# A gated cross-attention block on 8 cores: memsets, clips and evacuations moved to ScalarE, maxima split behind their transpose, differences in four parts, all orders rewritten

## The chip, the cores and the metric

The kernel runs on all 8 cores of one Trainium2 chip. Each core has five engines with queues of their own: TensorE (PE), VectorE (DVE), ScalarE (ACT), GpSimd (POOL) and SyncE (SP), which here only issues transfers. An engine takes its instructions strictly in order, and waits on semaphores that other engines raise. The metric is device time in microseconds of the slowest core, as the median of several executions.

## The reference, cut to what matters

```python
def _layernorm(x): return (x - mean) / sqrt(var + 1e-5)
def block(x, ctx):                          # x, ctx: 32 x 128 x 256, 16 heads of 16
    h = _layernorm(x)
    h = ln1(h + mha(h, h, h, mask_s))       # "A", self attention
    h = ln2(h + mha(h, ctx, ctx, mask_b))   # "B", cross attention
    h = ln3(h + relu(h @ w1 + b1) @ w2 + b2)            # "C", 256 -> 1024 -> 256
    x = x + tanh(g_xattn) * h
    q = act_quant(_layernorm(x))            # "E": rounded to 8 bits by row
    y = act_quant(silu(q @ wq(w_gate)) * (q @ wq(w_up))) # weights rounded to -1, 0, 1
    return x + tanh(g_ffn) * (y @ wq(w_down))
```

`wq` scales a weight by its mean absolute value, rounds it and clips it to [-1, 1]. Softmax takes the row maximum off the scores first.

## The kernel before

Each core has 4 batches of 128 tokens, handled as two groups of two (g = 0, 1; b = 0, 1 within a group; k in stage E). All weights are loaded by every core. The work of a group is cut into named steps: `Ap` and `Bp` (layer norm, transposes T, projections K, Q, V of attention A and B), `smax`, `M`, `scores`, `values`, `O`, `W`, `N` of A and B, then C (T, F, F2, stats, apply) and E (norm, quant, TQ, GU, R, Q2, DN). Steps named `set` prepare weights and masks once.

There is no planner at run time. The table `ORDER` lists, engine by engine, the steps in the order in which that engine issues them (a step has a part on each engine that takes part in it); `BANK` says which of three PSUM banks (`lin_A`, `lin_B`, `lin_C`) a step's product goes to; `FILL` gives steps on PE some dummy matmuls (`occupy`, L678: 128x512 of the identity) to run just ahead of them. A step that uses a bank waits until the one before it there is evacuated.

How one block of attention goes, for 8 heads at a time (`hf`):

- `smax` (PE L802 to L809, DVE L1174): scores with queries on the partitions, four heads in a bank, and DVE's negated row maximum into `nm`. After the fourth, DVE splits the maxima into a high and a low bf16 part (L1182, L1184) in `nm2`.
- `M`: PE turns `nm2` (L820), ACT evacuates it as `mT` (L1019).
- `scores` (PE L834 to L841): scores again, with keys on the partitions, and the maximum added by a product of `mT` with `head_row`. ACT exponentiates twice, to f32 (`e`, L1012) and to f16 (`ehi`, L1014); POOL takes the difference `elo` (L1408, 128x1024).
- `values` (PE L857 to L860) multiply `ehi` and `elo` with the values; DVE divides by the sums (L1193, L1195). `O` turns the result (PE L871, DVE copies it out at L584), `W` projects it (DVE L1205 adds and starts the layer norm, POOL's power at L1399), `N` (DVE L1213, L1221) ends the norm.

Stage C: `F` evacuates through ReLU, the first half on ACT (L580) and the second on DVE (L582); `F2` waits for both halves. Stage E: ACT rounds the input (`quant`, L1030), PE turns it (TQ), `GU` are four products of 512 columns; ACT does the tanh (L1049), DVE the two products (L1288, L1293) and the maxima (`R`, `Q2`); ACT rounds both halves (L1037), PE turns them (DN.0, DN.1), ACT evacuates (L1053), and DN.2 multiplies with the third weight, evacuated by DVE (L1318) and stored.

`set` steps that matter here: `zero` (DVE L1092) clears the lower 64 partitions of the four tiles `stk_Q`, `stk_K`, which `smax` waits for; `rows` splits the biases (DVE L1096, L1097), writes them to memory and reads them back as rows `brows` (SP L633 to L636); `spread` (POOL L1390) copies them for the projections. `abs`, `mean`, `scale`, `clip` round one of three weights of 128x2048: ACT L975 and L979, DVE L1122 and L1123. POOL's constants (L1354 to L1362) end with the clearing of `brows`; PE, DVE and ACT start their work behind the count `N_FIRST`, thus behind that.

## Time and profile before

| | |
|---|---|
| three runs | 185.07, 185.87 (median), 186.68 us |
| profiled execution | 186.81 us, its slowest core spans 185.0 us |
| spans of the 8 cores | 179.9 to 185.0 us, granted TensorE clock 0.979 to 1.000 |
| busy, slowest core | PE 156.4, DVE 125.7, ACT 83.3, POOL 61.0 us |

The profile is of core 3, the slowest. PE's busy time holds the 73 dummy matmuls of `FILL`, which stand where PE would otherwise idle. The first score product of attention A is at 33.1 us, attention B begins at 79 us, stage C of the first group at 106 us; the last product ends at 182.3 us.

### The profile page before, as it was taken

What the parts mean: (1) busy time and instruction counts of PE and PEld (TensorE: products, weight loads), DVE (VectorE), ACT (ScalarE), POOL (GpSimd) and SP (SyncE); (2) the same over time, 40 slices, a digit from 0 to 9 for tenths busy, and PEclk for the clock granted to TensorE, in tenths of its full rate; (3) what the DMA queues carried; (4) which work ended last, traced back from release to release, by engine and by line L of the source; (5) the groups of instructions that cost most, each with busy time, mean ns of one, the idle gap of its engine ahead of it and who ended that gap; (6) DMA issues with size and microseconds to landing.
All of it is one profiled execution on the core that took longest, in us unless ns stands there. A gap on an engine that the chain in (4) does not pass through costs nothing.

```text
span 185.0 us, 3700 instructions; the slowest of 8 cores (179.9 to 185.0 us)
## 1 busy us (share of the span) xinstructions
PE 156.4 (85%) x1435; PEld 118.3 (64%) x1435; DVE 125.7 (68%) x322; ACT 83.3 (45%) x117; POOL 61.0 (33%) x63
## 2 busy tenths in 40 slices
PE   0267999599799899699897599999999999986783
PEld 0035877368688677477765389889869778842341
DVE  0734386974375878477898952998479887789561
ACT  1413152209665439477851355423632543343561
POOL 7515600004444518743620542845341111011000
PEclk9999999969999999999999999999999999999798
DMA  5636895273249802890019200000000000100001
GB/s 132 186 79 264 127 128 202 57 113 93 76 154 164 367 9 58 250 147 5 0 47 204 94 4 2 4 0 4 0 0 4 0 0 0 34 0 22 6 0 57
DMA packets 8025, 14.29 MB, mean 77 GB/s; under 512 B 1456, under 2 KB 6214, under 8 KB 7369
## 3 DMA queue, kind: packets, MB, share of 16 engines
q1 hardware_dynamic: 7398, 13.92, 30.7%
q10 hardware_dynamic: 611, 0.15, 0.5%
q8 instruction: 11, 0.18, 0.4%
q14 instruction: 5, 0.04, 0.1%
HBM read 9.34 MB, written 0.54 MB: 53 GB/s over the span
## 4 chain that ended last, share of the span: by engine, by line
PE 60%; issue 13%; DVE 12%; ACT 8%; POOL 5%; POOLq 0%; DVEq 0%; ACTq 0%
PE lin_C L701 12%; PE lin_A L701 7%; PE lin_B L701 7%; PE smax L809 3%; PE st L841 3%; PE st L839 3%; ACT ehi L1014 2%; ACT e L1012 2%; PE smax L805 2%; PE lin_B L909 2%; PE lin_A L678 2%; PE smax L802 1%; PE lin_A L909 1%; PE st L834 1%; POOL brows L1362 1%
## 5 line engine op out<-in xcount | busy, mean ns | idle before, releaser
L1408 POOL TENSOR_TENSOR elo<-e,ehi 128x1024 f16<-128x1024 f32 x16 | 34.1, 2129 | 49.1 <-ACT ehi L1014 48.9
L1399 POOL TENSOR_TENSOR lrs<-lve,neghalf 128x1 f32<-128x1 f32 (+1 forms) x18 | 11.4, 634 | 50.6 <-DVE lve L1144 50.4
L839 PE MATMUL st<-stk_Q,stk_K 128*128 128x128 f16 x128 | 16.9, 219 | 0.5 <-ACT ehi L1014 0.5
L1174 DVE TENSOR_REDUCE nm_A<-smax 128x4 f32<-128x512 f32 x16 | 10.6, 687 | 5.4 <-PE smax L809 5.4
L809 PEld LDWEIGHTS smax<-stk_K,stk_Q 128*128 128x128 f16 x128 | 10.4, 102 | 5.1 <-issue 0.8
L1012 ACT ACTIVATE e<-st,xcol 128x1024 f32<-128x1024 f32 x8 | 8.9, 1114 | 10.0 <-PE st L841 10.0
L839 PEld LDWEIGHTS st<-stk_Q,stk_K 128*128 128x128 f16 x128 | 12.5, 98 | 1.2 <-ACT ehi L1014 0.6
L809 PE MATMUL smax<-stk_K,stk_Q 128*128 128x128 f16 x128 | 13.1, 228 | 0.0
L1174 DVE TENSOR_REDUCE nm_B<-smax 128x4 f32<-128x512 f32 x16 | 10.4, 682 | 3.8 <-PE smax L809 3.7
L1012 ACT ACTIVATE e<-st 128x1024 f32<-128x1024 f32 x8 | 8.2, 1025 | 9.2 <-PE st L841 9.2
L678 PE MATMUL lin_B<-identb 128*128 128x512 bf16 x21 | 6.5, 403 | 5.9 <-POOL brows L1362 5.1
L857 PE MATMUL av<-vhi_all,ehi 128*128 128x17 f16 x128 | 11.1, 171 | 0.0
L860 PE MATMUL av<-vhi_all,elo 128*128 128x17 f16 x128 | 11.1, 170 | 0.0
L857 PEld LDWEIGHTS av<-vhi_all,ehi 128*128 128x128 f16 x128 | 10.3, 96 | 0.5
L860 PEld LDWEIGHTS av<-vhi_all,elo 128*128 128x128 f16 x128 | 10.0, 96 | 0.0
L701 PE MATMUL lin_C<-hT_C,w 128*128 128x128 f32 x64 | 9.3, 288 | 0.0
L701 PE MATMUL lin_B<-hT_C,w 128*128 128x128 f32 x64 | 9.3, 288 | 0.0
L802 PE MATMUL smax<-mask_add,ident_huge 128*128 128x512 bf16 x16 | 6.8, 426 | 2.5 <-DVE nm_A L1174 2.5
L1014 ACT ACTIVATE ehi<-st,xcol 128x1024 f16<-128x1024 f32 x8 | 8.9, 1108 | 0.0
L841 PE MATMUL st<-mT_A,head_row 128*128 128x128 bf16 x64 | 8.9, 219 | 0.0
L701 PEld LDWEIGHTS lin_B<-hT_C,w 128*128 128x128 f32 x64 | 8.4, 192 | 0.2
L701 PEld LDWEIGHTS lin_C<-hT_C,w 128*128 128x128 f32 x64 | 8.4, 192 | 0.2
(277 smaller groups left out, 435.0 us busy)
## 6 DMA issues: line engine op xcount, KB each, us to landing
w<-in_ff_w SPq DMA_DIRECT2D x2, 1024.0 KB, 6.7
late<-in_pairs SPq DMA_DIRECT2D x2, 512.0 KB, 5.7
stk_Q<-qk_AQ SPq DMA_DIRECT2D x8, 128.0 KB, 3.7
stk_K<-qk_AK SPq DMA_DIRECT2D x8, 128.0 KB, 4.4
...
```

Of the source, the lines that this page charges most:

```text
L678: eng.matmul(bank, identb[:, :], identb[:, :].unsqueeze(1).to_broadcast([P, 4, P]), start=True, stop=True)
L701: mm = eng.matmul(dst, lhs(k), rhs(k), start=(start and k == 0), stop=(end and k == n_k - 1))
L809: mm = eng.matmul(bank[:, i * P:(i + 1) * P], stk[g, "Q"][:, h, tok], stk[g, "K"][:, h, tok], start=False, stop=True, skip_group_check=True)
L839: eng.matmul(dst, stk[st_.g, "K"][:, h, tok], stk[st_.g, "Q"][:, h, tok], start=(s == "B"), stop=False, skip_group_check=True)
L841: mm = eng.matmul(dst, head_row[:, h, :], mT[s][:, b, :], start=False, stop=True, skip_group_check=True)
L857: eng.matmul(dst, high_e, vhi[s][st_.g][:, b, h, :], start=True, stop=False, skip_group_check=True)
L860: mm = eng.matmul(dst, low_e, vhi[s][st_.g][:, b, h, :], start=False, stop=True, skip_group_check=True)
L1012: eng.activation(e32[:, (n - 1) % 2, :], st[:, :], ACT.Exp, scale=SCORE, bias=mask)
L1014: eng.activation(ehi[:, (n - 1) % NE, :], st[:, :], ACT.Exp, scale=SCORE, bias=mask).then_inc(st_drained, 1)
L1174: eng.tensor_reduce(nm[s][:, b, 4 * part:4 * part + 4], smax[(turn - 1) % 2][:, :].rearrange("p (h k) -> p h k", h=4), AX_X, ALU.max, nega ...
L1399: eng.tensor_tensor(lrs[n][:, a:b], lve[n][:, a:b], neghalf[:, 0:b - a], ALU.pow).then_inc(ln_rstd[n], 1)
L1408: eng.tensor_tensor(elo[:, (k - 1) % NE, :], e32[:, (k - 1) % 2, :], ehi[:, (k - 1) % NE, :], ALU.subtract).then_inc(elo_ready, 1)
```

## The change

- Clearing the lower halves of `stk` goes from DVE to ACT (a copy of a zero block of `ident`). A clip is one instruction of DVE (to [-1, 1] around MAGIC, in f32) and then one of ACT (takes MAGIC off, writes bf16) instead of two of DVE; the first transpose of stage C waits for all three (`u_ternary`).
- `O` and the second half of `F` are evacuated by ACT.
- `nm` itself is transposed, in f32; ACT writes the high part into rows 0 to 15 of `mT`, DVE the low part into rows 32 to 47.
- `elo` is made in four parts of 256 columns; `values` wait for a part per two heads.
- `quant` is DVE's, and the second half of Q2's rounding too. F2 and DN.2 wait for their halves one after the other.
- `brows` is cleared after the start count (7 instead of 8), and through f32.
- `ORDER`, `BANK` and `FILL` are rewritten: 44 dummy matmuls instead of 73.

The tables' rows are left out below but for one of `FILL`.

```diff
+EPARTS = 4
 EVACUATES = {
-    "T": "ACT", "O": "DVE", "F0": "ACT", "F1": "DVE",
+    "T": "ACT", "O": "ACT", "F0": "ACT", "F1": "ACT",
 }
 
 
...
 FILL = """
-    0:Ap.T=2 1:Ap.T=4 0:Bp.K=3 1:Ap.Q=1 0:A.M.0=1 0:set.mean.0=2 0:A.values.1.0=1 1:Bp.K=1
...
+    0:A.smax.0.0=1 0:A.M.0=4 0:A.smax.1.3=1 0:A.values.0.0=3 0:A.O.1=3 1:A.smax.1.0=1
...
-        N_FIRST = 8
-        N_CONST = N_FIRST + 3
+        N_FIRST = 7
+        N_CONST = N_FIRST + 4
...
-                    eng.wait_ge(u_const, N_FIRST)
+                    eng.wait_ge(u_const, N_FIRST + 1)
...
                         eng.wait_ge(u_late, 3)
+                        eng.wait_ge(u_ternary, 3)
...
-                eng.wait_ge(max_ready[s], G * st_.g + b + 1)
-                eng.transpose(bank[:, :].bitcast(BF16)[:, 0:P], nm2[s][:, b, :], identb[:, :]).then_inc(fill, 1)
+                eng.wait_ge(smax_drained, count("smax", st_.g, (s, "smax", b, 3)))
+                eng.transpose(bank[0:NH, 0:P], nm[s][:, b, :], ident[:, :]).then_inc(fill, 1)
...
-                eng.wait_ge(elo_ready, n)
                 for i in range(8):
+                    if i % (8 // EPARTS) == 0:
+                        eng.wait_ge(elo_ready, (n - 1) * EPARTS + i // (8 // EPARTS) + 1)
                     h = 8 * hf + i
                     dst = av[:, h * VA:h * VA + VA]
                     high_e, low_e = ehi[:, (n - 1) % NE, i * P:(i + 1) * P], elo[:, (n - 1) % NE, i * P:(i + 1) * P]
...
-                    for j2 in range(2):
-                        eng.wait_ge(*st_.read(("C", "F", k, j2)))
+                    eng.wait_ge(*st_.read(("C", "F", k, 0)))
-                    mm = products(bank[:, 0:D], lambda c: fT[:, k, c, :],
-                                  lambda c: w2[:, c, :], FC, start=False)
+                    products(bank[:, 0:D], lambda c: fT[:, k, c, :], lambda c: w2[:, c, :], FC // 2, start=False, end=False)
+                    eng.wait_ge(*st_.read(("C", "F", k, 1)))
+                    mm = products(bank[:, 0:D], lambda c: fT[:, k, FC // 2 + c, :], lambda c: w2[:, FC // 2 + c, :], FC // 2,
+                                  start=False)
                 if kind == "GU":
...
-                    eng.wait_ge(*st_.read(("E", "DN", k, 1)))
+                    eng.wait_ge(*st_.read(("E", "DN", k, 0)))
                     for f in range(FC):
+                        if f == FC // 2:
+                            eng.wait_ge(*st_.read(("E", "DN", k, 1)))
                         mm = eng.matmul(bank[:, 0:D], q2T[:, f, :], wdT[:, f, :], start=(f == 0), stop=(f == FC - 1))
                 mm.then_inc(fill, 1)
...
+                elif what == "zero":
+                    eng.activation(stk[n // 2, "QK"[n % 2]][QROWS:P, :, :].rearrange("p h n -> p (h n)").bitcast(F32).rearrange(
+                        "p (r c) -> p r c", c=QROWS), ident[QROWS:P, 0:QROWS].unsqueeze(1).to_broadcast(
+                        [P - QROWS, NH * T // (2 * QROWS), QROWS]), ACT.Copy).then_inc(u_zero, 1)
...
+                elif what == "clip":
+                    eng.wait_ge(u_clip, n + 1)
+                    eng.activation(ternary[n], raw[10 + n], ACT.Copy, bias=-MAGIC).then_inc(u_ternary, 1)
...
-                    eng.activation(mT[s][:, b, :], bank[:, :].bitcast(BF16)[:, 0:P], ACT.Copy).then_inc(drain, 1)
+                    if g == 0 and b == 0:
+                        eng.wait_ge(u_heads, N_HEADS)
+                    eng.activation(mT[s][0:NH, b, :], bank[0:NH, 0:P], ACT.Copy).then_inc(max_hi[s], 1)
...
-                if name == "quant":
-
-                    eng.wait_ge(ln_out[4], G * g + k + 1)
-                    eng.activation(q1m[:, k, :], h4[:, k, :], ACT.Identity, scale=c1[:, k:k + 1],
-                                   bias=magic_col[:, 0:1]).then_inc(q_ready, 1)
...
-                    for h in range(2):
-                        wait(eng, *(st_.full(("E", "DN", k - 1, h)) if k else st_.full(("E", "DN", G - 1, h), back=1)))
-                        eng.activation(q2m[:, h * 512:(h + 1) * 512], z2[:, h * 512:(h + 1) * 512], ACT.Identity,
-                                       scale=s2[:, 0:1], bias=magic_col[:, 0:1]).then_inc(q2_ready, 1)
+                    wait(eng, *(st_.full(("E", "DN", k - 1, 0)) if k else st_.full(("E", "DN", G - 1, 0), back=1)))
+                    eng.activation(q2m[:, 0:512], z2[:, 0:512], ACT.Identity,
+                                   scale=s2[:, 0:1], bias=magic_col[:, 0:1]).then_inc(q2_ready[0], 1)
...
-                elif what == "zero":
-                    eng.memset(stk[n // 2, "QK"[n % 2]][QROWS:P, :, :].rearrange("p h n -> p (h n)").bitcast(F32),
-                               0.0).then_inc(u_zero, 1)
...
                     eng.wait_ge(u_tq, n + 1)
-                    setup(eng.tensor_scalar(raw[10 + n], raw[10 + n], MAGIC, 1.0, ALU.subtract, ALU.min), u_clip, 2 * n + 1)
-                    eng.tensor_scalar(ternary[n], raw[10 + n], -1.0, None, ALU.max).then_inc(u_clip, 1)
+                    eng.tensor_scalar(raw[10 + n], raw[10 + n], MAGIC - 1.0, MAGIC + 1.0, ALU.max, ALU.min).then_inc(u_clip, 1)
                 elif what == "scales":
                     eng.wait_ge(u_act, 2)
...
                                       ALU.max, negate=True).then_inc(smax_drained, 1)
-                    if part < 3:
-                        return
-
-                    eng.wait_ge(smax_drained, count("smax", g, st_.step))
-                    if g == 0 and b == 0:
-                        eng.wait_ge(u_heads, N_HEADS)
-                    eng.tensor_copy(nm2[s][:, b, 0:NH], nm[s][:, b, :]).then_inc(max_hi[s], 1)
+                elif what == "M":
+                    bank, fill, drain, before, after = st_.job()
                     eng.wait_ge(max_hi[s], G * g + b + 1)
-                    eng.tensor_tensor(nm2[s][:, b, NH:2 * NH], nm[s][:, b, :], nm2[s][:, b, 0:NH],
-                                      ALU.subtract).then_inc(max_ready[s], 1)
+                    eng.tensor_tensor(mT[s][LO:MROWS, b, :], bank[0:NH, 0:P], mT[s][0:NH, b, :],
+                                      ALU.subtract).then_inc(drain, 1)
                 elif what == "values":
 
                     if part == 0:
...
+                    eng.wait_ge(ln_out[4], v)
+                    eng.tensor_scalar(q1m[:, k, :], h4[:, k, :], c1[:, k:k + 1], MAGIC, ALU.mult, ALU.add).then_inc(q_ready, 1)
...
+                    eng.wait_ge(scale2, v)
+                    wait(eng, *(st_.full(("E", "DN", k - 1, 1)) if k else st_.full(("E", "DN", G - 1, 1), back=1)))
+                    eng.tensor_scalar(q2m[:, 512:1024], z2[:, 512:1024], s2[:, 0:1], MAGIC, ALU.mult, ALU.add).then_inc(q2_ready[1], 1)
...
-            const(eng.memset(brows[:, :], 0.0))
...
+                    const(eng.memset(brows[:, :].bitcast(F32), 0.0))
...
-                    eng.tensor_tensor(elo[:, (k - 1) % NE, :], e32[:, (k - 1) % 2, :], ehi[:, (k - 1) % NE, :],
-                                      ALU.subtract).then_inc(elo_ready, 1)
+                    for q in range(EPARTS):
+                        at = slice(q * 1024 // EPARTS, (q + 1) * 1024 // EPARTS)
+                        eng.tensor_tensor(elo[:, (k - 1) % NE, at], e32[:, (k - 1) % 2, at], ehi[:, (k - 1) % NE, at],
+                                          ALU.subtract).then_inc(elo_ready, 1)
```

Three places show how instructions move. First, VectorE between the masks and the first split of maxima (`nm_A` gets the maxima, `qk_BK`, `vlo_B` are low parts of the projections for attention B). Rows that follow each other with the same form are one row with a count. Before:

```order
L1092 MEMSET stk_K 64x2048
L1160 SCALAR_TENSOR_TENSOR qk_BK<-lin_A,qk_BK 128x512
L1152 SCALAR_TENSOR_TENSOR vlo_B<-lin_C,vhi_all 128x512
L1092 MEMSET stk_Q 64x2048
L1092 MEMSET stk_K 64x2048
L1174 TENSOR_REDUCE nm_A<-smax 128x4
L1160 SCALAR_TENSOR_TENSOR qk_AQ<-lin_C,qk_AQ 128x512
L1174 TENSOR_REDUCE nm_A<-smax 128x4 x3
L1182 CAST nm_A<-nm_A 128x16
L1184 TENSOR_TENSOR nm_A<-nm_A 128x16
```

Now, the same stretch of VectorE:

```order
L1105 COPY w_BQ<-late 128x256
L1105 COPY w_BK<-late 128x256
L1178 TENSOR_REDUCE nm_A<-smax 128x4 x4
L1183 TENSOR_TENSOR mT_A<-lin_C,mT_A 16x128
L1164 SCALAR_TENSOR_TENSOR qk_AK<-lin_A,qk_AK 128x512
L1178 TENSOR_REDUCE nm_A<-smax 128x4 x3
```

Three of the four memsets stood here; the low parts of `Bp.K` and `Bp.V` and the products that they follow on PE (eight matmuls of `w_BVO`, four of `w_BK` with biases) now come behind the first `scores`. ACT's memsets stand one before `w.1`, one before the second group's first transpose is evacuated, and two before the second group's K.

Second, VectorE from the second clip to the first layer norm of attention B (`wuT`, `wdT` are rounded weights, `mw` the mean, `res_B` the projected rows). Before:

```order
L1122 TENSOR_SCALAR late<-late 128x2048
L1123 TENSOR_SCALAR wuT<-late 128x2048
L1160 SCALAR_TENSOR_TENSOR qk_BQ<-lin_B,qk_BQ 128x512
L1174 TENSOR_REDUCE nm_B<-smax1 128x4
L1182 CAST nm2_B<-nm_B 128x16
L1184 TENSOR_TENSOR nm2_B<-nm_B,nm2_B 128x16
L1193 RECIPROCAL rsum<-av 128x16
L1195 TENSOR_TENSOR o_B<-av,rsum 128x256
L584 COPY oT_B<-lin_B 128x256
L1122 TENSOR_SCALAR late<-late 128x2048
L1123 TENSOR_SCALAR wdT<-late 128x2048
L1205 TENSOR_TENSOR res_B<-lin_C,h10 128x256
```

Now, VectorE from the same clip on:

```order
L1127 TENSOR_SCALAR late<-late 128x2048
L1121 TENSOR_SCALAR mw<-lin_A 128x1
L1123 RECIPROCAL sw<-mw 128x1
L1124 MEMSET carrier 1x1
L1178 TENSOR_REDUCE nm_B<-smax0 128x4
L1178 TENSOR_REDUCE nm_B<-smax1 128x4
L1183 TENSOR_TENSOR mT_B<-lin_B,mT_B 16x128
L1164 SCALAR_TENSOR_TENSOR qk_BQ<-lin_C,qk_BQ 128x512
L1192 RECIPROCAL rsum<-av 128x16
L1194 TENSOR_TENSOR o_B<-av,rsum 128x256
L1127 TENSOR_SCALAR late<-late 128x2048
L1204 TENSOR_TENSOR res_B<-lin_A,h10 128x256
```

The second halves of the clips and the copy of `O` are gone, the mean's small steps stand behind the clip, and behind these rows five maxima of the second group now precede the norm `h2` (before, they followed it).

Third, the tail. VectorE from the last but one scale `s2` (row L1311, now L1312), before:

```order
L1311 TENSOR_SCALAR s2<-r2,kap 128x1
L1312 TENSOR_SCALAR od<-t2,kd 128x1
L1288 SCALAR_TENSOR_TENSOR late<-late,lin_B 128x512
L1293 TENSOR_TENSOR late<-late,lin_C 128x512
L1288 SCALAR_TENSOR_TENSOR late<-tanhg1,lin_A 128x512
L1297 TENSOR_REDUCE am2<-late 128x1
L1300 TENSOR_SCALAR ta<-am2,kap 128x1
L1293 TENSOR_TENSOR late<-late,lin_A 128x512
L1304 TENSOR_REDUCE am2<-late 128x1
L1307 SCALAR_TENSOR_TENSOR t2<-am2,kap,ta 128x1
L1309 RECIPROCAL r2<-t2 128x1
L1311 TENSOR_SCALAR s2<-r2,kap 128x1
```

Now, VectorE behind the same scale:

```order
L1316 TENSOR_SCALAR od<-t2,kd 128x1
L1289 SCALAR_TENSOR_TENSOR late<-late,lin_B 128x512
L1294 TENSOR_TENSOR late<-late,lin_A 128x512
L1298 TENSOR_REDUCE am2<-late 128x1
L1301 TENSOR_SCALAR ta<-am2,kap 128x1
L1322 SCALAR_TENSOR_TENSOR late<-lin_C,od,late 128x256
L1289 SCALAR_TENSOR_TENSOR late<-tanhg1,lin_A 128x512
L1294 TENSOR_TENSOR late<-late,lin_B 128x512
L1305 TENSOR_REDUCE am2<-late 128x1
L1308 SCALAR_TENSOR_TENSOR t2<-am2,kap,ta 128x1
L1310 RECIPROCAL r2<-t2 128x1
L1312 TENSOR_SCALAR s2<-r2,kap 128x1
```

The maximum of the first half stands ahead of the wait for the second tanh, and so does a store's last step. On PE around the last `F2` (eight products of `w2`), before:

```order
L713 MATMUL lin_A<-brows,level 128x256
L701 MATMUL lin_A<-w2,late 128x256 x8
L678 MATMUL lin_C<-identb 128x512 x3
L909 MATMUL lin_C<-wgT,q1T 128x512 x2
L909 MATMUL lin_B<-wuT,q1T 128x512 x2
L678 MATMUL lin_B<-identb 128x512 x2
L915 MATMUL lin_B<-ident,late 128x128 x4
L909 MATMUL lin_A<-wuT,q1T 128x512 x2
L678 MATMUL lin_C<-identb 128x512
```

Now, PE around the same `F2`:

```order
L912 MATMUL lin_A<-wgT,q1T 128x512 x2
L713 MATMUL lin_C<-brows,level 128x256
L701 MATMUL lin_C<-w2,late 128x256 x8
L912 MATMUL lin_B<-wuT,q1T 128x512 x2
L678 MATMUL lin_A<-identb 128x512 x2
L918 MATMUL lin_A<-ident,late 128x128 x4
L750 MATMUL lin_B<-ident,late 128x128 x2
L678 MATMUL lin_C<-identb 128x512
```

Behind it came seven products of GU (L909), six of the groups of four transposes (L915), one pair of TQ's and three of DN.2 (L919); now nine (L912), eight (L918), two pairs and four (L924), so that two of GU, two groups, one pair and one DN.2 have moved from ahead of `F2` to behind it.

## Rows read from the trace of the kernel before

**Rows 1.** Page of the slowest core: busy us, share of the span, instructions.

```profile
PE 156.4 (85%) x1435; PEld 118.3 (64%) x1435; DVE 125.7 (68%) x322; ACT 83.3 (45%) x117; POOL 61.0 (33%) x63
```

**Rows 2.** Stages of 10 us: PE, PEld, DVE, ACT, POOL busy (count), clock, DMA share, GB/s.

```profile
30.00:40.00 10.00, 7.46 (x45) 4.56 (x44) 8.51 (x12) 1.32 (x4) 0.00 (x0) 0.86 0.39 94
...
90.00:100.00 10.00, 7.98 (x86) 5.58 (x85) 9.11 (x16) 4.94 (x6) 2.13 (x1) 1.00 0.41 67
...
100.00:110.00 10.00, 7.92 (x82) 6.07 (x82) 8.56 (x18) 4.51 (x5) 3.69 (x3) 1.00 0.24 94
...
150.00:160.00 10.00, 10.00 (x76) 8.20 (x75) 7.71 (x25) 3.97 (x8) 1.31 (x2) 1.00 0.03 9
...
170.00:180.00 10.00, 7.89 (x36) 3.88 (x36) 6.63 (x17) 5.45 (x9) 0.00 (x0) 0.83 0.04 13
```

**Rows 3.** Timeline, start: start us, us, engine, line, op, out<-in [idle before <-releaser].

```profile
2.62 2.45 POOL L1362 MEMSET brows<- 128x2816 f16 x1
...
5.10 0.41 DVE L1096 TENSOR_SCALAR e<-e 22x128 f16<-22x128 f32 x1 [5.10 <-POOL brows L1362]
...
13.08 1.88 POOL L1390 COPY brows_qk<-brows 128x1024 f16<-128x1024 f16 x1 [4.94 <-DMA brows<-brow]
```

**Rows 4.** SyncE's waits (us, times, longest); x, us from issue to landing.

```profile
SPq L635 <- DMA brow<-e: 3.1, 1, 3.1
...
DMA to landing us min/median/max: 3.5/5.3/7.0
```

**Rows 5.** Timeline, VectorE: a memset before the first maxima, and their split.

```profile
26.79 1.76 DVE L1092 MEMSET stk_K<- 64x2048 f32 x1 [0.48 <-issue]
...
39.03 0.17 DVE L1182 CAST nm_A<-nm_A 128x16 bf16<-128x16 f32 x1
```

**Rows 6.** Chain of waits: start us, us, what (products, dummies, transposes, DN.2).

```profile
23.29 1.73 PE lin_C L701 x8
...
66.22 0.43 PE smax L678 x2
...
150.35 0.44 PE lin_B L915 x4
...
178.24 0.93 PE lin_C L919 x8
```

**Rows 7.** Timeline, cross attention of the first group: POOL and VectorE.

```profile
91.49 2.13 POOL L1408 TENSOR_TENSOR elo<-e,ehi 128x1024 f16<-128x1024 f32 x1 [1.51 <-ACT ehi L1014]
...
92.08 2.63 DVE L1122 TENSOR_SCALAR late<-late 128x2048 f32<-128x2048 f32 x1
...
99.14 1.22 DVE L1122 TENSOR_SCALAR late<-late 128x2048 f32<-128x2048 f32 x1
...
103.56 2.13 POOL L1408 TENSOR_TENSOR elo<-e,ehi 128x1024 f16<-128x1024 f32 x1
...
103.56 2.41 DVE L1221 SCALAR_TENSOR_TENSOR h<-res_B,lrs,ln_all 128x256 f32<-128x256 f32 x1
```

**Rows 8.** Groups by line: busy us, mean ns | idle before.

```profile
L975 ACT ACTIVATE wgT<-late 128x2048 bf16<-128x2048 f32 x1 | 1.9, 1912 | 0.0
...
L1123 DVE TENSOR_SCALAR wuT<-late 128x2048 bf16<-128x2048 f32 x1 | 1.2, 1226 | 0.0
...
L1221 DVE SCALAR_TENSOR_TENSOR h<-res_A,lrs,ln_all 128x256 f32<-128x256 f32 x4 | 1.9, 485 | 1.1 <-POOL lrs L1399 1.0
...
L1012 ACT ACTIVATE e<-st 128x1024 f32<-128x1024 f32 x8 | 8.2, 1025 | 9.2 <-PE st L841 9.2
```

**Rows 9.** Timeline, POOL: two additions of 256 elements.

```profile
116.81 1.42 POOL L1428 TENSOR_TENSOR x<-x,ln_all 128x256 f32<-128x256 f32 x2
```

**Rows 10.** Timeline, the tail: the last two scales on VectorE, the last product.

```profile
171.04 0.21 DVE L1311 TENSOR_SCALAR s<-r,kap 128x1 f32<-128x1 f32 x1
...
178.06 0.21 DVE L1311 TENSOR_SCALAR s<-r,kap 128x1 f32<-128x1 f32 x1
...
181.29 1.05 PE L919 MATMUL lin_B<-wdT,q2T 128*128 128x256 bf16 x8 [0.32 <-ACT q2T L1053]
```

163 lines of the change are left out of this document (81 added, 82 removed).

## The prediction

> **What bounds the kernel now.** I read the page's busy times first, then the stages of 10 us, then the chain of waits, and last the timelines of the stretches in which TensorE idles. TensorE is the fullest engine [rows 1], so for each stretch the question is whether it is short of time or kept waiting. At 150 to 160 us it has not a moment free [rows 2]; there only less work ahead of an item makes that item earlier. At 30 to 40 and at 90 to 110 us it lacks 2.5 and 4.1 us of 10 and 20, while VectorE is 8.51, 9.11 and 8.56 busy [rows 2]: there VectorE sets the pace, and its time counts. Part of TensorE's busy time is no work: 73 dummy matmuls at 0.215 us each, two in 0.43 [rows 6], 15.7 us in all, stand where the program expects a wait. At the start and in the tail the path is latency: a chain through small transfers and POOL first, a chain VectorE, ScalarE, TensorE, VectorE last.
>
> **The change, part by part.** The sum is made against the profiled execution, 186.81 us; the median of the runs, 185.87, lies 0.94 below it.
>
> (a) Start. The clearing of `brows` takes 2.45 us on POOL, and VectorE's split of the biases starts the moment it ends, at 5.10 [rows 3]. From there on all hangs on that split: write, read back, the copy of `brows_qk` at 13.08, and TensorE's first bias product behind that [rows 3]. With the count at 7 the split can start at 2.6 if the biases are there. Their landing has no row; between 0 (they land only at 5.10) and 2.45 us are to be had. The nearest row is the write that SyncE waits 3.1 us for [rows 4]: issued at 0.73, the biases would be there near 3.8, and I take **1.3 us**. SyncE now does this round trip ahead of the load of x for the second group, which so starts near 8.9 instead of 2.1 us, and the loads behind it stay where they are. x lands 3.5 to 7.0 us after its issue [rows 4], at 12.4 to 15.9; its statistics now stand on VectorE ahead of the first low part of Q, due near 16.7. At the late end it holds that up by some 0.4 us; I take nothing.
>
> (b) First maxima. Between 26.79 and 39.03 VectorE does three memsets of 1.76 us each with waits of 0.4 to 0.5 ahead of them [rows 5], and the first maxima, for which TensorE waits, stand behind. The fourth memset stood earlier, under no one's wait. Removed from VectorE are 6.6 us with the waits, and the two low parts of `Bp.K` and `Bp.V` move behind; a low part and a copy come in. But eight products of `Bp.V`, 1.73 us [rows 6], and as much for `Bp.K`, are TensorE's work that is now owed later, 3.6 us. Of about 7 us gained on VectorE some 3.5 are left. ScalarE pays: four copies of 2048 columns, nearest row 1.91 us each [rows 8]. It is idle enough for them, 1.32 us busy at 30 to 40 [rows 2], but one stands ahead of the evacuation that the second group's Q waits for, and two ahead of its K: if that cover is gone, TensorE waits up to 1.9 us. I take half of it off: **2.5 us**, with ends of 0 and 7.
>
> (c) Attention A, 40 to 80 us. 13 dummy matmuls instead of 14, TensorE full. The split of the maxima loses two small instructions of VectorE at 0.17 [rows 5] and gets one more handover between engines; the copies of `O` leave VectorE. I take **0**, with ends of 2 us either way, since ScalarE, which makes the exponentials, gets the `O`s and clips into its queue.
>
> (d) Attention B of the first group, 79 to 110 us. On VectorE two second halves of clips go, 1.23 us each [rows 8]. And there are blocked instructions: the clip at 92.08 takes 2.63 where the next takes 1.22, and the norm at 103.56 takes 2.41 us where its mean elsewhere is 0.485; both end when POOL's difference of 2.13 us, begun at 91.49 and 103.56, has ended or just after [rows 7, 8]. The difference in four parts lets VectorE in between two parts, so at most about a quarter of that block stays: of 1.41 and 1.93 some 2.5 us go. With the copy of an `O` VectorE gains 5.4 us in a stage where it sets the pace, and five maxima of the second group, at which nothing in the first waits, are now ahead of the norm and must be taken off where TensorE needs that norm. What TensorE can win is its idle 4.1 us [rows 2] and the 13 dummies at 0.215 [rows 6] in this stretch, 6.9 us. I take **4.5**, ends 1.5 and 6.9. The new wait of stage C's first transpose for ScalarE's last clip (1.9 us behind VectorE's part) holds TensorE's whole queue; VectorE's maxima and the norm stand between and cover it. Without them it would cost its 1.9.
>
> The Trainium skill, Advanced Engine Details and Errata, Mode Summary, says that GpSimd's instructions and VectorE's two-port ones block each other. The two rows above agree with it. By that alone POOL, busy longer in the four parts, could block as much in total as before, and (d) would be about 2 instead of 4.5 us; this is taken up in the third rival.
>
> (e) Tail. Around the last F2 two products of GU (four matmuls of 512 columns, 0.86), two groups of transposes (0.44 each), a DN.2 (0.93) and a TQ (about 0.2) move from ahead of it to behind [rows 6], 2.9 us of TensorE's time in a stretch where TensorE is full [rows 2]. Behind it VectorE's way from one scale to the last takes 7.0 us, 171.04 to 178.06 [rows 10]; with the maximum of the first half ahead of the tanh's wait, and the fourth product no longer in the third's bank, about 5.8. Against that VectorE gets the rounding of `quant` and of half of Q2, some 0.5 us each, into its queue. From the last scale on, ScalarE's two evacuations stay in line, but half of the last product, 1.05 us [rows 10], is done by then: 0.6. Sum 2.9 + 1.2 - 1.0 + 0.6 = 3.7; since TensorE there has waits that may take the place of these, **3.3 us**, ends 1 and 4.
>
> (f) Costs. POOL's parts: two additions of 256 columns take 1.42 [rows 9], so four parts 2.84 instead of 2.13 [rows 7], 16 times: POOL gets 11 us more, between nothing (0.53 a part) and that. The values' last quarter comes 0.7 us later, the first 1.4 earlier, and TensorE takes other work in between. I take **-0.5 us**, ends 0 and -3.
>
> The Trainium skill, GPSIMD Engine Reference, section 3.1, gives about 2.6 cycles per element for such an operation, an estimate of 0.55 us for 256 columns at its 1.2 GHz: by that the parts cost next to nothing, and (f) would be 0.
>
> Sum: 1.3 + 2.5 + 0 + 4.5 + 3.3 - 0.5 = 11.1; 186.81 - 11.1 = 175.7, and by the median **174.8 us**. Not all ends come together; this case's own range is 170.5 to 179.5.
>
> **The rivals.**
>
> 1. TensorE is the bound in the middle too: what VectorE gains in (b) and (d) is filled by work that TensorE has to do anyway. For: it is 85% busy [rows 1], and full at 150 to 160 [rows 2]. Against: idle time at 30 to 40 and 90 to 110, and 13 dummies in (d) alone, lie in the stretches that change. Left are (a) and (e): 186.81 - 4.6 - 0.94 = **181.3 us**.
>
> 2. More: the terms near their upper ends, with 2.4, 4.5, 6.5 and 4 us for (a), (b), (d) and (e), no cost: 17.4 off, **168.5 us**.
>
> 3. Nothing: the biases land late, ScalarE's memsets eat (b), POOL's longer occupation blocks VectorE as much as before and (d) is 2, the tail gives 1, and (f) costs 2: about **185 us**. For: POOL does get longer.
>
> 4. Slower: ScalarE's queue. Eight evacuations of `O` now stand in it between the exponentials. An `O` waits for the values, these for POOL, and the exponentials queued behind it wait too, though their scores are ready. An exponential pair takes 2 x 1.025 us [rows 8]; if each `O` holds the pair behind it by as much as a pair lasts, 8 x 2.05 = 16.4 us are lost, 5.3 more than the 11.1 gained: **191 us**. It decides from 1.4 us per `O` on. Against: ScalarE waited 9.2 us for the scores ahead of the eight exponentials of attention A [rows 8], so it has slack to spend there.
>
> **How the numbers follow.** Forecast 0.61, first rival 0.13, second 0.07, third 0.10, fourth 0.09. The forecast is that of the likeliest case. The range goes from 169.5, which takes in about half of the second rival, to 183, which takes in the first; outside are the third and the fourth with 0.19 together, which leaves the likeliest case nearly whole. A measurement of this kernel tells 1% from no change. Faster by over 1%: 0.61 + 0.13 + 0.07 = 0.81; within 1%: 0.10; slower: 0.09.
>
> **What would show it.** (a): the split of the biases starts near 3.8 and `brows_qk` near 11.8. (b): the maxima of the first batch done near 33 us (39.03 before [rows 5], less (a) and some 5 of VectorE's 7) and no memset on VectorE. (d): no norm of VectorE longer than 1 us, and TensorE idle for less than 2 us between the second clip and the first F. (e): less than 20 us from the end of the last F2 to the last product. (f): parts of 0.5 to 0.7 us. Wrong it would be if ScalarE shows idle time ahead of an `O` with scores ready behind it, if TensorE's granted clock falls below that of before (0.86 at 30 to 40 and 0.83 at 170 to 180 us [rows 2]) because fewer dummies keep it busy, or if new waits stand where the dummies were.

## The result and the profile after

The changed kernel takes **175.65 us** (median of 4 runs, 174.98 to 175.92), the kernel before 185.66 (4 runs, 185.07 to 186.68). The ratio is 0.9466, 95% interval 0.9423 to 0.9508: 10 us faster. The forecast was 174.8. The sum lands where it was put, but several of its steps missed, and that the misses cancel is luck; most of what follows is about that.

The page of the slowest core after, busy us by engine, answers to [rows 1]:

```profile
PE 146.8 (85%) x1406; PEld 114.0 (66%) x1406; DVE 108.4 (62%) x303; ACT 95.3 (55%) x128; POOL 65.2 (38%) x111
```

VectorE has lost 17 us, ScalarE has gained 12 and GpSimd 4. TensorE has lost 9.6: 29 dummies fewer are 6.2 of it, and most of the rest goes with the clock, since core 2 of before, at full clock, is 153.0 busy with the same program. Its share is the same. The stages of that core (core 7), with the columns of [rows 2]:

```profile
30.00:40.00 10.00, 9.64 (x92) 6.52 (x90) 7.30 (x15) 4.93 (x8) 1.61 (x3) 1.00 0.73 160
90.00:100.00 10.00, 9.14 (x125) 6.43 (x123) 6.74 (x17) 9.49 (x9) 6.06 (x11) 1.00 0.59 159
100.00:110.00 10.00, 10.00 (x124) 9.40 (x122) 5.24 (x15) 5.99 (x9) 5.76 (x10) 1.00 0.01 3
150.00:160.00 10.00, 8.27 (x46) 4.25 (x45) 9.46 (x32) 4.86 (x10) 1.14 (x2) 1.00 0.05 16
```

At 30 to 40 TensorE works 9.64 instead of 7.46 us, and at 90 to 110 it idles 0.9 instead of 4.1. The shortage has moved behind the last F2, to 150 to 160, where VectorE is 9.46 busy. And the clock column reads 1.00 at 30 to 40, where [rows 2] read 0.86.

**Which core to compare.** The time is that of the slowest core, and the cores of one execution lie up to 5.1 us apart, as much as the largest parts of the change. Spans and mean granted clocks of two cores each, before and after:

```profile
core 2: 179.9 us, clock 1.000
core 3: 185.0 us, clock 0.979
```

```profile
core 2: 172.0 us, clock 0.999
core 7: 173.5 us, clock 0.997
```

All rows ahead of the prediction come from core 3 of before. Core 2 runs the same program at full clock and is 5.1 us shorter. It is the fair partner for a core of after, and the four stretches of the sum can be read from it. The first product of attention A's and of attention B's maxima on TensorE, core 2 before:

```profile
30.05 0.38 PE L802 MATMUL smax<-mask_add,ident_huge 128*128 128x512 bf16 x1
...
75.17 0.38 PE L805 MATMUL smax<-xrow,huge_row 128*128 128x512 bf16 x1
```

and core 2 after:

```profile
29.01 0.38 PE L803 MATMUL smax<-mask_add,ident_huge 128*128 128x512 bf16 x1
...
71.48 0.38 PE L806 MATMUL smax<-xrow,huge_row 128*128 128x512 bf16 x1
```

VectorE's evacuations of the third and the last F2, the last two scales and the last output, core 2 before:

```profile
145.34 0.42 DVE L1231 TENSOR_TENSOR late<-lin_C,h 128x256 f32<-128x256 f32 x1
...
158.13 0.42 DVE L1231 TENSOR_TENSOR late<-lin_A,h 128x256 f32<-128x256 f32 x1 [0.23 <-PE lin_A L701]
...
167.17 0.21 DVE L1311 TENSOR_SCALAR s<-r,kap 128x1 f32<-128x1 f32 x1
172.97 0.21 DVE L1311 TENSOR_SCALAR s<-r,kap 128x1 f32<-128x1 f32 x1
...
177.28 0.48 DVE L1318 SCALAR_TENSOR_TENSOR late<-lin_B,od,x 128x256 f32<-128x256 f32 x1 [2.68 <-PE lin_B L919]
```

and core 2 after:

```profile
138.36 0.41 DVE L1230 TENSOR_TENSOR late<-lin_A,h 128x256 f32<-128x256 f32 x1
146.91 0.42 DVE L1230 TENSOR_TENSOR late<-lin_C,h 128x256 f32<-128x256 f32 x1 [0.37 <-PE lin_C L701]
...
159.33 0.21 DVE L1312 TENSOR_SCALAR s<-r,kap 128x1 f32<-128x1 f32 x1
...
165.73 0.21 DVE L1312 TENSOR_SCALAR s<-r,kap 128x1 f32<-128x1 f32 x1
...
169.42 0.48 DVE L1322 SCALAR_TENSOR_TENSOR late<-lin_C,od,x 128x256 f32<-128x256 f32 x1 [2.44 <-PE lin_C L924]
```

From these rows, beside the prediction's terms:

| stretch, core 2 | before | after | gain | taken |
|---|---|---|---|---|
| start to first product of A's maxima | 30.05 | 29.01 | 1.04 | (a) 1.3 |
| to first product of B's maxima | 45.12 | 42.47 | 2.65 | (b)+(c) 2.5 |
| to the evacuation of the third F2 | 70.17 | 66.88 | 3.29 | (d)+(f) 4.0 |
| to the last output | 31.94 | 31.06 | 0.88 | (e) 3.3 |
| sum | | | 7.86 | 11.1 |

The slowest cores' last product ends at 182.34 [rows 10: 181.29 + 1.05] before and 170.79 after, 11.55 apart. The 3.7 us that 7.86 leaves over belong to no part of the sum: core 3 of before reached the first maxima at 33.10, 3.05 behind core 2, and lost 2.05 more on the way at its lower clock; core 7 of after was 1.40 behind core 2 and lost nothing more.

Over more executions the picture is the same. Before, 29 executions: 52 cores at a mean clock of 0.995 or more have a mean span of 180.59 us, 81 cores at 0.974 to 0.985 one of 183.34, and the 99 others 182.1. After, 4 executions: 28 of 32 cores at 0.995 or more, 172.0, and none below 0.99. So 8.6 us is the gain at full clock, and a lower clock goes with a span 2.8 longer. The slowest core of before is one at 0.979 or less in 21 of the 29 executions and never one at full clock. Of the 10.0 us between the medians, 1.4 are left to this.

Some executions of any kernel here run disturbed; they are left out of all medians and means, so four of the labels below rest on two or three.

### The profile page after: what moved, and what is told of

Same layout as the page of the kernel before. It is cut to its first block, busy times and chain, and to the rows that moved or that the text cites. A ratio compares the mean times of both kernels' runs of the same rounds, so it can differ in the third digit from the quotient of the medians.

```text
span 173.5 us, 3698 instructions; the slowest of 8 cores (171.3 to 173.5 us)
## 1 busy us (share of the span) xinstructions
PE 146.8 (85%) x1406; PEld 114.0 (66%) x1406; DVE 108.4 (62%) x303; ACT 95.3 (55%) x128; POOL 65.2 (38%) x111
## 4 chain that ended last, share of the span: by engine, by line
PE 52%; issue 15%; POOL 14%; DVE 11%; ACT 6%; POOLq 0%; DVEq 0%; ACTq 0%
PE lin_C L701 12%; PE lin_A L701 10%; POOL elo L1414 7%; PE lin_B L701 6%; PE smax L810 2%; PE st L840 2%; PE st L842 2%; POOL lrs L1403 2%; DVE late L1294 2%; PE smax L803 1%; PE lin_A L912 1%; PE smax L806 1%; DVE am L1305 1%; ACT late L991 1%; PE st L835 1%
## 5 line engine op out<-in xcount | busy, mean ns | idle before, releaser
L1414 POOL TENSOR_TENSOR elo<-e,ehi 128x256 f16<-128x256 f32 x64 | 42.1, 689 | 45.6 <-ACT ehi L1026 45.6
L1403 POOL TENSOR_TENSOR lrs<-lve,neghalf 128x1 f32<-128x1 f32 (+1 forms) x18 | 10.7, 596 | 38.2 <-DVE lve L1148 38.0
L810 PEld LDWEIGHTS smax<-stk_K,stk_Q 128*128 128x128 f16 x128 | 9.8, 98 | 4.7
L810 PE MATMUL smax<-stk_K,stk_Q 128*128 128x128 f16 x128 | 12.4, 219 | 0.0
L862 PE MATMUL av<-vhi_all,elo 128*128 128x17 f16 x128 | 11.1, 170 | 0.0
L745 PE MATMUL lin_C<-ident,h 128*128 128x128 f32 x16 | 3.0, 317 | 8.8 <-DVE h L1335 7.7
L745 PEld LDWEIGHTS lin_C<-ident,h 128*128 128x128 f32 x16 | 2.0, 160 | 9.5 <-issue 9.5
```

Of the source, the lines that this page charges most:

```text
L745: mm = eng.transpose(bank[:, at:at + P], src[:, b, c * P:(c + 1) * P], ident[:, :])
L810: mm = eng.matmul(bank[:, i * P:(i + 1) * P], stk[g, "Q"][:, h, tok], stk[g, "K"][:, h, tok], start=False, stop=True, skip_group_check=True)
L862: mm = eng.matmul(dst, low_e, vhi[s][st_.g][:, b, h, :], start=False, stop=True, skip_group_check=True)
L1403: eng.tensor_tensor(lrs[n][:, a:b], lve[n][:, a:b], neghalf[:, 0:b - a], ALU.pow).then_inc(ln_rstd[n], 1)
L1414: eng.tensor_tensor(elo[:, (k - 1) % NE, at], e32[:, (k - 1) % 2, at], ehi[:, (k - 1) % NE, at], ALU.subtract).then_inc(elo_ready, 1)
```

## The experiments

Each runs on all cores. "Stretch" is the time from the first product of A's maxima to the end of the last product on one core (after, core 2: 140.36; before, core 2: 147.19), which leaves the spread of the start out.

| label | us, median | ratio to before, 95% | mean clock | stretch (core) |
|---|---|---|---|---|
| changed kernel | 175.65 | 0.9466 (0.9423 to 0.9508) | 0.998 | 140.36 (2) |
| s1_start | 186.04 | 1.0006 (0.9966 to 1.0047) | 0.989 | 147.22 (2) |
| s2_parts1 | 174.50 | 0.9401 (0.9341 to 0.9461) | 0.999 | 140.53 (2) |
| s3_zero | 182.19 | 0.9799 (0.9716 to 0.9883) | 0.981 | 145.85 (2) |
| s4_nofill | 176.92 | 0.9528 (0.9461 to 0.9596) | 0.971 | 142.25 (3) |
| t1_tail | 175.20 | 0.9427 (0.9367 to 0.9488) | 0.998 | 140.91 (2) |
| t2_quant | 178.21 | 0.9584 (0.9526 to 0.9641) | 0.998 | 143.65 (4) |
| t3_o | 181.30 | 0.9754 (0.9684 to 0.9824) | 0.996 | 146.41 (3) |
| t4_before_nofill | 187.46 (2 runs) | none | 0.940 | |
| u1_clip | 175.62 | 0.9436 (0.9384 to 0.9488) | 1.000 | 141.38 (2) |
| u2_split | 176.79 | 0.9495 (0.9458 to 0.9531) | 0.999 | 142.59 (2) |
| u3_two | 182.24 (2 runs) | 0.9791 (0.9738 to 0.9845) | 0.998 | 145.47 (2) |
| v_best | 174.84 | 0.9393 (0.9362 to 0.9425) | 0.999 | 140.73 (2) |

**The start alone, on the kernel before.**

```diff
-        N_FIRST = 8
-        N_CONST = N_FIRST + 3
+        N_FIRST = 7
+        N_CONST = N_FIRST + 4
-            const(eng.memset(brows[:, :], 0.0))
+                    const(eng.memset(brows[:, :].bitcast(F32), 0.0))   # now behind the seventh constant
-        0:set.load.x 0:set.rows ...
+        0:set.rows 0:set.load.x ...
```

> The kernel before with part (a) alone: the clearing of brows behind the first seven constants on POOL, and SyncE's round trip of the biases ahead of the load of x for the second group. By the prediction's term: 1.3 us off, 184.4 us, ratio 0.993. By the two traces, in which brows_qk is copied 1.0 us earlier (12.07 instead of 13.08): 184.7. If the start is hidden behind other waits: 185.7, ratio 1.000. If the slowest core's fallen clock is decided at the start: more than 2 us off, 183.5 or less.

Time 1.0006: nothing that this measurement can show. The cores say a little more: those at full clock have a mean span of 179.9 instead of 180.6, and core 2 reaches the first maxima at 28.98 instead of 30.05, with the same stretch behind. So (a) is worth 0.7 to 1.1 us on a core, and less than the clock's scatter in the time.

**The difference in one instruction again, in the changed kernel.**

```diff
-EPARTS = 4
+EPARTS = 1
```

> The changed kernel with POOL's difference in one instruction per unit again. By the prediction ((d) owes 2.5 us to the parts through VectorE's block, (f) costs 0.5): 2.0 slower, 177.6 us, and instructions of VectorE of over 2 us are back at 80 to 110 us. If the parts cost more than they give (16 x 0.43 us of POOL, on whose work the values wait): same or faster, 174.5 to 175.7.

It is not slower: 174.50, every one of its four runs (174.26 to 174.85) below every run of the changed kernel. So it is not the four parts that bring what (d) expects of them. One long instruction of VectorE did come back, a norm that takes 0.48 in the changed kernel:

```profile
108.39 1.89 DVE L1212 SCALAR_TENSOR_TENSOR res_B<-res_B,lmv,ln_all 128x256 f32<-128x256 f32 x1
```

but TensorE has no wait for it, and the stretch differs by 0.17. The norm that was blocked at 103.56 before [rows 7] takes 0.48 in this run too: in the new order it does not meet the difference. The parts have a cost of their own; four of them on GpSimd, changed kernel, core 2:

```profile
86.97 2.55 POOL L1414 TENSOR_TENSOR elo<-e,ehi 128x256 f16<-128x256 f32 x4 [4.08 <-ACT ehi L1026]
```

2.55 us against 2.13 for one piece [rows 7]. The mean span of all cores falls by 0.4 without them, the time by 1.1.

**The memsets back on VectorE, in the changed kernel.**

```diff
 ACT:  -0:set.zero.0 ... -0:set.zero.1 ... -0:set.zero.2 -0:set.zero.3
 DVE:  0:Ap.N +0:set.zero.0 ... 0:set.mask +0:set.zero.1 0:set.w.4 0:set.w.5 +0:set.zero.2 +0:set.zero.3 0:A.smax.0.0
-      eng.activation(stk[...], ident[...].to_broadcast(...), ACT.Copy)
+      eng.memset(stk[...], 0.0)
```

> The changed kernel with the four memsets back on VectorE, where they stood before relative to their neighbours, and none on ScalarE. By the prediction's term (b): 2.5 slower, 178.2 us, first exponential about 2.5 later. By the trace of after, where the first batch's maxima come 5.3 us earlier but TensorE owes 3.7 and ScalarE's memset lies on the chain at 20.4: 1.0 slower, 176.6. If TensorE is the bound there: 175.7, unchanged. If VectorE's four times 1.76 us count in full: up to 7 slower, 182.

6.5 us slower, near the end that counts VectorE's time in full. The stretch is 5.5 longer, all of it ahead of B's first maxima (47.94 us from A's first product to B's instead of 42.47), and the clock falls on every core. A stage of core 2:

```profile
30.00:40.00 10.00, 5.91 (x48) 3.81 (x49) 7.68 (x10) 0.46 (x2) 0.00 (x0) 0.66 0.46 131
```

TensorE works 5.91 of 10 us, where it works 9.63 in the changed kernel; VectorE's last two memsets stand at 29.41 and 31.55. The mean granted clock of the stretch is 0.66, and 0.66 or 0.67 on all eight cores, against 1.00 in the changed kernel: part of it runs at the lower of the two levels, 1.2 instead of 2.4 GHz. How much of the 5.5 is the clock's and how much the wait's is not separated. The reading of the two traces (1.0 us) was wrong.

**The eight copies of O back on VectorE, in the changed kernel.**

```diff
-    "T": "ACT", "O": "ACT", ...
+    "T": "ACT", "O": "DVE", ...
 DVE:  0:A.values.0.1 0:Bp.V +0:A.O.0 ...  1:A.values.1.1 1:A.N.0 0:B.smax.1.0 +1:A.O.1 0:set.mean.1 ...   (and six more)
```

> The changed kernel with the eight copies of O back on VectorE, placed as TensorE's order asks for them. By the prediction ((c) 0, within (d) one copy relieves VectorE): 0 to 0.5 slower, 175.7 to 176.2. If ScalarE is the pacer now at 80 to 100 us (8.77 and 9.49 of 10 busy) and the O's hold its exponentials: 1 to 2 faster, 174. If taking them off VectorE is where the unpredicted 3 us of attention A came from: 2 to 3 slower, 178.

5.7 us slower, stretch 6.05 longer; no theory had so much. TensorE's products W now wait for the copy; the two longest waits, core 3:

```profile
56.30 0.27 PE L686 MATMUL lin_C<-brows,level 128*128 128x256 f16 x1 [1.36 <-DVE oT_A L557]
...
83.41 0.28 PE L686 MATMUL lin_C<-brows,level 128*128 128x256 f16 x1 [1.53 <-DVE oT_A L557]
```

The copy itself takes 0.41 us. On VectorE it stands in line behind maxima and low parts; ScalarE is idle ahead of four of the eight in the changed kernel (core 2) and takes these as soon as they are there. At the place of the second wait TensorE waits 0.37 us there (core 3). What was moved is not 0.4 us of work but a place in a queue. B's first maxima come 1.7 us later than in the changed kernel (73.34 against 71.48, start 0.18 later), and the other 4.4 of the stretch are lost behind them.

**The clips' second half back on VectorE, in the changed kernel.**

```diff
-   eng.tensor_scalar(raw, raw, MAGIC - 1.0, MAGIC + 1.0, ALU.max, ALU.min)   # then ScalarE: copy, bias -MAGIC
+   eng.tensor_scalar(raw, raw, MAGIC, 1.0, ALU.subtract, ALU.min)
+   eng.tensor_scalar(ternary, raw, -1.0, None, ALU.max)
```

> The changed kernel with both halves of the three clips on VectorE again (a second instruction of 1.23 us each there, none on ScalarE). By the prediction's (d), which counts 2.46 us of VectorE for two of them in a stage where VectorE sets the pace: 1.5 to 2.5 slower, 177.5. If ScalarE is the pacer at 80 to 100 us: it loses three instructions of 1.9 us and the time falls by 1, 174.6. If a clip is nothing anyone waits for (the O's carry the gain): same, 175.3 to 176.

175.62, the same; the stretch is 1.02 longer, the mean span 0.6. One of the three clips shows, ahead of the last two maxima of a batch:

```profile
88.73 0.27 PE L810 MATMUL lin_B<-ident,nm_B 128*16 128x128 f32 x1 [0.99 <-DVE nm_B L1165]
```

**The maxima split ahead of the transpose again, in the changed kernel** (ScalarE then copies both parts, and VectorE's steps `M` are gone).

```diff
-   eng.transpose(bank[0:NH, 0:P], nm[s][:, b, :], ident)
+   eng.tensor_copy(nm2[s][:, b, 0:NH], nm[s][:, b, :])
+   eng.tensor_tensor(nm2[s][:, b, NH:2 * NH], nm[s][:, b, :], nm2[s][:, b, 0:NH], ALU.subtract)
+   eng.transpose(bank.bitcast(BF16)[:, 0:P], nm2[s][:, b, :], identb)
```

> The changed kernel with the split of the maxima ahead of the transpose again (a cast and a difference of 0.17 us on VectorE per batch, one copy on ScalarE, no difference behind it). By the prediction (c) that is 0 on balance: 175.3 to 176. If the handover ScalarE, VectorE, TensorE behind the transpose (0.27 and 0.28 us with waits of 0.5 us around them) costs 0.5 per batch: 8 x 0.5 less where exposed, 172 to 174. If the two small instructions counted double in blocks by POOL (1.44 us for the cast at 115.94 before): 1 to 2 slower, 177.

1.1 us slower, stretch 2.2 longer, all but 0.06 of it behind B's first maxima. Two of its splits on core 2, VectorE's difference and TensorE's wait for it:

```profile
87.51 0.62 DVE L1171 TENSOR_TENSOR nm_B<-nm_B 128x16 bf16<-128x16 f32 x1
...
99.40 0.59 DVE L1171 TENSOR_TENSOR nm_B<-nm_B 128x16 bf16<-128x16 f32 x1
```

```profile
88.28 0.22 PE L807 MATMUL lin_B<-identb,nm_B 128*128 128x128 bf16 x1 [0.60 <-DVE nm_B L1171]
...
100.14 0.22 PE L807 MATMUL lin_B<-identb,nm_B 128*128 128x128 bf16 x1 [1.21 <-DVE nm_B L1171]
```

TensorE waits here 0.60 and 1.21 us for two instructions of 0.17 each at best. They stand between the last maximum and the transpose, and beside them GpSimd is at its parts (from 87.44 and from 97.41, 2.56 us each). Over the whole run TensorE waits four times for the split, 2.84 us together; in the changed kernel it waits twice for the low part behind the transpose, 0.54 and 0.56. That fits the third theory by sign and size, but no run takes GpSimd's share apart from that of the place in the chain.

**quant and Q2 back on ScalarE, in the changed kernel.**

```diff
-   eng.tensor_scalar(q1m, h4, c1, MAGIC, ALU.mult, ALU.add)                 # VectorE
+   eng.activation(q1m, h4, ACT.Identity, scale=c1, bias=magic_col)          # ScalarE, ahead of E.TQ
-   eng.tensor_scalar(q2m[:, 512:1024], z2[:, 512:1024], s2, MAGIC, ...)     # VectorE
+   eng.activation(q2m[:, 512:1024], z2[:, 512:1024], ACT.Identity, scale=s2, bias=magic_col)
```

> The changed kernel with the rounding of quant and both halves of Q2 on ScalarE, as before. The prediction charged 1.0 us for having them on VectorE: 1.0 faster, 174.6. If VectorE's sum of work bounds the tail, five instructions fewer (2 x 0.35, 3 x 0.49): 1.5 to 2.0 faster, 174. If the last Q2's two halves in line on ScalarE (0.81 each) cost what the split had won: 0.5 slower, 176.1.

2.6 us slower, stretch 3.3 longer, 2.4 of it behind the evacuation of the last F2. TensorE's transposes of the quantised row wait twice, core 4:

```profile
149.89 0.41 PE L739 MATMUL lin_B<-ident,late 128*128 128x128 f32 x2 [1.26 <-ACT late L1032]
...
160.31 0.41 PE L739 MATMUL lin_C<-ident,late 128*128 128x128 f32 x2 [1.26 <-ACT late L1032]
```

From the last F2's evacuation to the first of the two scales it takes 14.04 us (147.37 to 161.41) instead of 12.42, from scale to scale 6.94 instead of 6.40. VectorE has the row in hand when its factor is ready; ScalarE must be told, gets it behind another evacuation and is slower (0.59 against 0.35).

**VectorE's order behind the last F2, in the changed kernel.**

```diff
-        1:C.F2.1 0:E.GU.1.3 0:E.Q2.1 1:C.stats.1 0:E.DN.0.2 1:E.GU.0.0 1:C.apply.1
+        1:C.F2.1 1:C.stats.1 0:E.GU.1.3 0:E.Q2.1 1:C.apply.1 0:E.DN.0.2 1:E.GU.0.0
```

> The changed kernel with two steps moved on VectorE alone: the statistics of the last F2 directly behind its evacuation, ahead of 0:E.GU.1.3 and 0:E.Q2.1, and the step behind them (C.apply) ahead of the output 0:E.DN.0.2. If VectorE's order is what made the tail 2.0 us longer than predicted (last F2 to the statistics 3.2 us): 1.5 to 2.5 faster, 173.5. If it is VectorE's sum of work behind the last F2 (19 us nearly without a gap): same, 175.3 to 176. If 0:E.DN.0.1 and its values wait for the Q2 put behind: slower by 0.5 to 1.

Same: 175.20 with overlapping intervals, and the stretch is 0.55 longer. The order of these steps is not what fills the tail. That it is VectorE's sum of work is not shown either: t2_quant takes four instructions, 1.8 us, off VectorE behind the last F2, and the tail gets longer.

**No dummies, in the changed kernel and in the kernel before.**

```diff
-FILL = {item(word.split("=")[0]): int(word.split("=")[1]) for word in FILL.split()}
+FILL = {}
```

> The changed kernel with none of its 44 dummy matmuls (9.5 us of TensorE's busy time). If they only fill waits and now and then stand in the way: 174.5 to 175.7 us, clock 0.99 to 1.00 as now. If they are what keeps the clock up: granted clock under 0.97 in several stretches, and 2 to 5 us slower, 178 to 181.

> The kernel before with none of its 73 dummy matmuls (15.7 us of TensorE's busy time). If they keep the clock: the mean granted clock falls from 0.988 to 0.96 or lower and the time grows by 1 to 3 us, to 187 to 189, as the changed kernel's did by 1.3. If the dummies were in the way of work: 1 to 3 faster, 183 to 185.

Both get slower, by 1.3 and by about 1.5 us, and both lose clock, 0.998 to 0.971 and 0.988 to 0.940. The second figure is weak: the four executions of t4_before_nofill lie between 186.50 and 190.08, at much the same clock (0.936 to 0.942). The stage that fell in the slowest core of the first (core 5):

```profile
90.00:100.00 10.00, 7.63 (x106) 6.31 (x104) 5.52 (x15) 8.57 (x9) 4.96 (x9) 0.83 0.68 159
```

So dummies do hold the clock in both kernels. That the lost time is the clock's is not shown: this core, the slowest of its execution, has the highest mean clock of the eight, 0.990. And the number of dummies cannot be what lifted the clock by the change, as there are fewer; the next run lifts it with the dummies of before.

**Two parts alone on the kernel before: memsets and O's on ScalarE.**

```diff
-    "T": "ACT", "O": "DVE", ...
+    "T": "ACT", "O": "ACT", ...
 ACT:  +0:set.zero.0 ... 0:Ap.V +0:set.zero.1 ... 1:Ap.Q +0:set.zero.2 +0:set.zero.3 ... 1:A.scores.0.0 +0:A.O.0 ...   (and seven more O)
```

> The kernel before with two parts of the change alone: the four memsets and the eight copies of O on ScalarE, the orders of TensorE, POOL and SyncE untouched. If these two parts carry the gain wherever they stand (undone in the changed kernel they cost 7.0 and 5.7): 7 to 10 off, 176 to 179. If they need the new order of TensorE, in which Bp.K and Bp.V stand behind the first maxima and two more products behind the O's: 2 to 4 off, 182 to 184. The prediction's own terms for the two, (b) with half of ScalarE's cover and 0: 2.5 to 4.5 off, 181.5 to 183.5.

182.24 in two runs (another came to 185.03), ratio 0.979: 3 to 4 us off, within the prediction's own range for the two and far from the 12 that undoing them costs. On core 2 only 1.7 of the stretch goes. The rest goes with the clock, which is 0.998 with the same 73 dummies as before. The stage of [rows 2], here core 2:

```profile
30.00:40.00 10.00, 8.38 (x79) 5.78 (x77) 7.05 (x14) 8.24 (x8) 1.12 (x1) 1.00 0.71 105
```

TensorE works 8.38 instead of 7.1 to 7.5 us there, and the clock stays up.

**A version from the two harmless edits**: one difference per unit, and the tail's order of t1_tail.

> The changed kernel with the difference in one instruction per unit and with VectorE's tail in the order statistics, C.apply, output. Alone they gave 174.5 and 175.2 against 175.65. If both count: 174.0. If the first alone counts: 174.5; if neither is more than noise: 175.2 to 176.

174.84, ratio 0.9393 (0.9362 to 0.9425). It is no better than the difference in one instruction alone (174.50). Both lie about 1 us under the changed kernel; their intervals overlap with its own, so this is likely and not shown.

## Why the prediction was right, and where it was not

The forecast of 174.8 holds against 175.65, and none of the rivals (181.3, 168.5, 185, 191) came about. But the sum got there with a term missing, (e) nearly four times too large, and (d) near its size with its shares wrong. That these cancel was luck.

**(a), 1.3 taken.** On core 7 of after the split of the biases started at 3.36 (3.8 forecast), released by the landing of the biases, and `brows_qk` was copied at 12.07 (11.8). Against core 3 of before that is 1.74 and 1.01 earlier: the write and read back took longer, which ate 0.7. Core 2 gained 1.04 at its first maxima. Right on a core; in the time of eight cores not to be measured.

**(b) and (c), 2.5 and 0.** Together 2.65 at full clock. The signs of (b) came: the first batch's maxima are done at 33.74 on core 7 (near 33 forecast), and VectorE has no such memset. Undone alone, the memsets cost 5.5 ahead of B's first maxima, 2.8 more than (b) and (c) gained together, so the new order without that part would be 2.8 behind the old one there (47.94 against 45.12, with the clock at 0.66 for a stretch). That this is the owed work of `Bp.K` and `Bp.V`, as (b) has it, is not shown. (c) as its own 0 does not hold: the O's are worth 1.7 up to B's maxima. The split of the maxima is worth 0.06 there, as forecast, but 2.2 behind, where it was not counted. The step that failed is the price of an instruction by its duration: 0.17 and 0.4 us, where TensorE stood behind the one for 0.6 to 1.2 and behind the other for 1.4 to 1.5.

**(d), 4.5 taken, 3.3 with (f).** The signs came: no norm takes more than 0.8 us, and TensorE idles 1.4 us between the second clip and the first F (core 7). The shares were wrong. The working put 2.5 us on blocked instructions that the four parts set free, 2.46 on the two clips and one copy of O beside them; with the clips back the stretch loses 1.0, with all O's back 4.4 behind B's first maxima, and with the difference in one piece nothing. The block itself was no mistake. In the kernel before TensorE did wait for the norm that ended at 105.97 [rows 7], here core 3:

```profile
106.07 0.41 PE L737 MATMUL lin_A<-ident,h 128*128 128x128 f32 x2 [1.47 <-issue]
```

These are the transposes of that norm. On all eight cores they begin 0.1 us after it ends and TensorE idles 1.46 or 1.47 us ahead of them. In the changed kernel and in s2_parts1 (core 2 of both) it does not wait there. So what took this wait away is the new order, in which the norm no longer meets the difference and the maxima stand ahead of it, and not the parts, to which the working gave it.

The Trainium skill, Advanced Engine Details and Errata, Mode Summary, has GpSimd's and VectorE's two-port instructions block each other. The runs agree as far as durations go: 1.89 against 0.48 for the norm in s2_parts1, 0.62 against 0.17 for the difference in u2_split; that these two run in one of that section's two-port modes no run shows. The price of a block in time was nothing where nobody waited, as in s2_parts1, and up to 1.5 us where TensorE did, as ahead of the transposes above.

**(e), 3.3 taken, 0.9 measured.** The largest piece failed: 2.9 us of work moved behind the last F2 were booked as a gain, and no term asked whether TensorE's waits behind it could take that work in. The work did move, and the last F2 came earlier: from the third F2's evacuation to the last's it takes 8.55 instead of 12.79 us, 4.24 less. But behind it 3.36 came back. From the last F2's evacuation to the last output, core 2 before and after, with the columns of [rows 2]:

```profile
158.13:177.28 19.15, 14.07 (x80) 7.33 (x78) 14.01 (x42) 9.93 (x16) 1.14 (x2) 1.00 0.04 14
```

```profile
146.91:169.42 22.51, 17.34 (x104) 9.76 (x102) 18.79 (x54) 10.07 (x17) 1.14 (x2) 1.00 0.06 19
```

TensorE works 3.27 us more there and idles as long as before, 5.17 against 5.08, in waits for VectorE and ScalarE: the moved work filled none of them.

Of the small pieces two missed as well. "7.0 us from one scale to the last, about 5.8 after": the 7.0 was read in a stretch at 0.83 of the clock [rows 2, 10]. At full clock it was 5.80 before and is 6.40 after, so there was a loss of 0.6 where 1.2 was counted as gain. "Rounding on VectorE costs 1.0": putting it back on ScalarE costs 2.6. The last held: half of the last product is done early (last scale to last output 4.31 before, 3.69 after, 0.62). What was said to show (e), less than 20 us from the end of the last F2 to the last product, missed: 22.5 from its evacuation. That number could not have shown it: on core 2 of before it was 19.1 already, and moved work can only lengthen it.

**(f), 0.5 taken.** 0.4 on the mean of all cores to 1.1 in the time, though the stretch of core 2 is 0.17 shorter with the parts. Four parts take 2.55 us, between the ends of 2.13 and 2.84. The Trainium skill, GPSIMD Engine Reference, section 3.1, gives cycles per element by which 256 columns are 0.55 us, an estimate; here a part takes 0.69 in the mean, so it goes against an (f) of 0.

**The missing term.** The granted clock. The text named a falling clock as what would make it wrong, and the clock rose. The sum was made against a profiled core that had lost 5.1 us to a late start and a lower clock, and no term asked what the change does to these. Between the two profiled executions they gave 3.7 of 11.55 us, a little more than the 3.2 that (a) to (f) lacked at full clock; between the medians it is 1.4 of 10.0, as the profiled execution of before was a long one.

**Fourth rival.** ScalarE's queue with eight O's in it was to cost up to 16 us. It is the other way round: undoing the O's costs 5.7 us, more than any other part but the memsets. ScalarE does idle ahead of four of the eight, by 0.23 to 3.23 us (core 2), without the loss that this rival feared.

**Open.** Undoing memsets, O's, clips, split, and quant with Q2 one by one costs 5.5, 6.05, 1.0, 2.2 and 3.3 of stretch, 18 in all, where the whole change gives 6.8. Two of them alone on the old order give 1.7 of their 11.5. So the parts are worth more with the new orders than with the old; how much the orders are worth by themselves was not measured. Nor was it shown what bounds the tail, where neither VectorE's order nor less work on it made the time shorter. Open too is what starts a core 3 us late in before: the spread of the first transfers is the likeliest, but no run isolates it.
